# Closing attention with more buffers, a longer lag, and one barrier at each stage's end

## The edit

The close gets four buffers of heads and sums and eight of rows. The bias is added in place in the rows' buffers. Rows of chunks 0 to 7 are loaded with the constants in the stage ahead (2 chunks before), heads and sums of chunks 0 to 3 with `first` (2 before). Add, moments and root move from one step behind the divide to two, offsets and norm from two to three, the store from four to seven. The loops of TensorE, GpSimd and VectorE in the close are written out (peel=NC). In all stages but the last the second barrier is replaced by a count on a semaphore, which the SyncE queue waits for before it loads the constants of the stage after the next one.

```diff
--- before.py
+++ after.py
@@ -49,10 +49,14 @@
     def block(self):
         return self.stack.enter_context(self.nc.Block())
 
-    def close(self, spent):
+    def close(self, spent, cleared):
+
         self.stack.close()
         self.nc.clear_and_free_semaphores(self.sems + spent)
-        self.nc.all_engine_barrier()
+        if cleared:
+            self.nc.gpsimd.sem_inc(cleared, 1)
+        else:
+            self.nc.all_engine_barrier()
 
 
 def nothing(*args):
@@ -72,8 +76,17 @@
     first: Callable = nothing
     finish: Callable = nothing
     parts: int = 1
+    cleared: tuple = ()
+
+    def own(self, eng):
+
+
+
+        if self.cleared:
+            eng.wait_ge(*self.cleared)
 
     def begin(self, eng):
+        self.own(eng)
         for part in range(self.parts):
             self.constants(eng, part)
 
@@ -649,6 +662,7 @@
 
 def attn_close(nc, side, x, heads, recips, proj_wT, proj_b_row, ident, x1):
 
+    H_RING, X_RING = 4, 8
...
-    h = [st.sb(f"h{i}", [P, DC, CH]) for i in range(2)]
-    recip = [st.sb(f"recip{i}", [HA, CH]) for i in range(2)]
-    xr = [st.sb(f"xr{i}", [P, TPC, D]) for i in range(2)]
-    xb = [st.sb(f"xb{i}", [P, TPC, D]) for i in range(2)]
+    h = [st.sb(f"h{i}", [P, DC, CH]) for i in range(H_RING)]
+    recip = [st.sb(f"recip{i}", [HA, CH]) for i in range(H_RING)]
+    xb = [st.sb(f"xb{i}", [P, TPC, D]) for i in range(X_RING)]
     hT = [st.sb(f"hT{i}", [P, DC, CH]) for i in range(2)]
     res = [st.sb(f"res{i}", [P, TPC, D]) for i in range(2)]
     out = [st.sb(f"out{i}", [P, TPC, D]) for i in range(2)]
...
     const_in = st.sem("const_in")
     set_ = st.sem("set")
-    h_in = [st.sem(f"h_in{i}") for i in range(2)]
-    x_in = [st.sem(f"x_in{i}") for i in range(2)]
+    h_in = [st.sem(f"h_in{i}") for i in range(H_RING)]
+    x_in = [st.sem(f"x_in{i}") for i in range(X_RING)]
     spread_done = st.sem("spread_done")
...
-    def load_h(eng, t, k, p):
+    def load_h(eng, t):
+        k, p, n = t // 2, t % 2, t % H_RING
         for g in range(QUADS):
-            eng.dma_start(recip[p][4 * g:4 * g + 4], recips[k, g, p].rearrange("(h r) f -> h (r f)", h=4)
-                          ).then_inc(h_in[p], 16)
-        eng.dma_start(h[p][:], heads[k].rearrange("(c r) n -> r c n", r=P)[:, :, p * CH:(p + 1) * CH]
-                      ).then_inc(h_in[p], 16)
-
-    def load_x(eng, t, p):
-        eng.dma_start(xr[p][:], xc[t]).then_inc(x_in[p], 16)
+            eng.dma_start(recip[n][4 * g:4 * g + 4], recips[k, g, p].rearrange("(h r) f -> h (r f)", h=4)
+                          ).then_inc(h_in[n], 16)
+        eng.dma_start(h[n][:], heads[k].rearrange("(c r) n -> r c n", r=P)[:, :, p * CH:(p + 1) * CH]
+                      ).then_inc(h_in[n], 16)
+
+    def load_x(eng, t):
+        eng.dma_start(xb[t % X_RING][:], xc[t]).then_inc(x_in[t % X_RING], 16)
 
     def constants(eng, part):
         eng.dma_start(w[:], proj_wT.rearrange("(c p) n -> p c n", p=P)).then_inc(const_in, 16)
         eng.dma_start(bias[:], proj_b_row.to_broadcast([P, D])).then_inc(const_in, 16)
         eng.dma_start(idf[:], ident).then_inc(const_in, 16)
-        for t in range(2):
-            load_x(eng, t, t)
+        for t in range(X_RING):
+            load_x(eng, t)
         eng.wait_ge(set_, 2)
         eng.dma_start(x1[:, 0], zero[:]).then_inc(zeros_out, 16)
 
     def first(eng):
-        for t in range(2):
-            load_h(eng, t, 0, t)
+        for t in range(H_RING):
+            load_h(eng, t)
 
     def finish(eng):
         for p in range(2):
@@ -727,17 +741,17 @@
         @blk.sync
         def _(sp):
             def load(t, k, p):
-                if t < 2:
-                    if t == 1:
-                        before.finish(sp)
-                    return
-                sp.wait_ge(hT_done, t * DC + DC)
-                sp.wait_ge(share_mm, t * DC + DC)
-                sp.sem_inc(passed, 1)
-                load_h(sp, t, k, p)
-                sp.wait_ge(xb_done, t + 1)
-                sp.sem_inc(passed, 1)
-                load_x(sp, t, p)
+                if t == 1:
+                    before.finish(sp)
+                if t >= H_RING:
+                    sp.wait_ge(hT_done, (t - H_RING) * DC + 3 * DC)
+                    sp.wait_ge(share_mm, (t - H_RING) * DC + 3 * DC)
+                    sp.sem_inc(passed, 1)
+                    load_h(sp, t)
+                if t >= X_RING:
+                    sp.wait_ge(added, (t - X_RING) * 2 + 6)
+                    sp.sem_inc(passed, 1)
+                    load_x(sp, t)
 
             def store(t, k, p):
                 sp.wait_ge(normed, t * TPC + 3 * TPC)
@@ -746,13 +760,15 @@
                              ).then_inc(stored[p], 16)
 
             def prepare_next(t, k, p):
-                if 2 <= t < 2 + after.parts:
-                    after.constants(sp, t - 2)
+                if t == H_RING:
+                    after.own(sp)
+                if H_RING <= t < H_RING + after.parts:
+                    after.constants(sp, t - H_RING)
                 if t == NC - 1:
                     sp.wait_ge(zeros_out, 16)
                     after.first(sp)
 
-            pipelined(sp, NC, [(load, 0), (prepare_next, 0), (store, 4)], peel=NC)
+            pipelined(sp, NC, [(load, 0), (prepare_next, 0), (store, H_RING + 3)], peel=NC)
 
         @blk.tensor
         def _(pe):
@@ -762,11 +778,12 @@
             pe.wait_ge(spread_done, 1)
 
             def share_out(t, k, p):
-                pe.wait_ge(h_in[p], k * 80 + 80)
+                n = t % H_RING
+                pe.wait_ge(h_in[n], t // H_RING * 80 + 80)
                 for c in range(DC):
                     pe.wait_ge(hT_done, t * DC + c + 1)
                     pe.matmul(share_ps[p][c][:], spread[:, 8 * c:8 * c + 8].rearrange("h x e -> h (x e)"),
-                              recip[p][:], start=True, stop=True).then_inc(share_mm, 1)
+                              recip[n][:], start=True, stop=True).then_inc(share_mm, 1)
 
             def project(t, k, p):
                 pe.wait_ge(hT_done, t * DC + 3 * DC)
@@ -778,7 +795,7 @@
                                            w[:, c], start=(c == 0), stop=(c == DC - 1))
                     mm.then_inc(y_mm, 1)
 
-            pipelined(pe, NC, [(share_out, 0), (project, 1)])
+            pipelined(pe, NC, [(share_out, 0), (project, 1)], peel=NC)
 
         @blk.scalar
         def _(act):
@@ -791,19 +808,18 @@
                     act.activation(out[p][:, a], res[p][:, a], ACT.Identity, bias=offset[p][:, a:a + 1],
                                    scale=rstd[p][:, a:a + 1]).then_inc(normed, 1)
 
-            pipelined(act, NC, [(norm, 2)])
+            pipelined(act, NC, [(norm, 3)])
 
         @blk.gpsimd
         def _(pool):
-            pool.sem_inc(xb_done, 2)
             for p in range(2):
                 pool.sem_inc(stored[p], 16)
             pool.wait_ge(const_in, 48)
 
             def add_bias(t, k, p):
-                pool.wait_ge(x_in[p], k * 16 + 16)
-                pool.wait_ge(added, t * 2 + 2)
-                pool.tensor_tensor(xb[p][:], xr[p][:], bias[:].rearrange("r (a c) -> r a c", a=1
+                n = t % X_RING
+                pool.wait_ge(x_in[n], t // X_RING * 16 + 16)
+                pool.tensor_tensor(xb[n][:], xb[n][:], bias[:].rearrange("r (a c) -> r a c", a=1
                                    ).to_broadcast([P, TPC, D]), ALU.add).then_inc(xb_done, 1)
 
             def root(t, k, p):
@@ -815,7 +831,7 @@
                     before.finish(pool)
                     after.clear(pool)
 
-            pipelined(pool, NC, [(add_bias, 0), (root, 1), (clear_next, 0)])
+            pipelined(pool, NC, [(add_bias, 0), (root, 2), (clear_next, 0)], peel=NC)
 
         @blk.vector
         def _(ve):
@@ -826,18 +842,19 @@
                            ).then_inc(spread_done, 1)
 
             def divide(t, k, p):
-                ve.wait_ge(h_in[p], k * 80 + 80)
+                n = t % H_RING
+                ve.wait_ge(h_in[n], t // H_RING * 80 + 80)
                 ve.wait_ge(y_mm, t * 2 + 2)
                 for c in range(DC):
                     ve.wait_ge(share_mm, t * DC + c + 1 + 2 * DC)
-                    ve.tensor_tensor(hT[p][:, c], h[p][:, c], share_ps[p][c][:], ALU.mult).then_inc(hT_done, 1)
+                    ve.tensor_tensor(hT[p][:, c], h[n][:, c], share_ps[p][c][:], ALU.mult).then_inc(hT_done, 1)
 
             def add(t, k, p):
                 ve.wait_ge(normed, t * TPC + TPC)
                 for j in range(2):
                     ve.wait_ge(y_mm, t * 2 + j + 5)
-                    ve.wait_ge(xb_done, t + 3)
-                    ve.tensor_tensor(res[p][:, 2 * j:2 * j + 2], y_ps[p][j][:], xb[p][:, 2 * j:2 * j + 2], ALU.add
+                    ve.wait_ge(xb_done, t + 1)
+                    ve.tensor_tensor(res[p][:, 2 * j:2 * j + 2], y_ps[p][j][:], xb[t % X_RING][:, 2 * j:2 * j + 2], ALU.add
                                      ).then_inc(added, 1)
 
```

(9 more changed lines are left out.)

## The computation

```python
def _layernorm(x, axis=-1, eps=1e-05):
    m = jnp.mean(x, axis=axis, keepdims=True)
    v = jnp.var(x, axis=axis, keepdims=True)
    return (x - m) / jnp.sqrt(v + eps)

# first sublayer, D = 256, H = 16
attn = jax.nn.softmax(scores, axis=-1)
out = jnp.einsum('bhqk,bhke->bhqe', attn, v)
out = jnp.transpose(out, (0, 2, 1, 3)).reshape(b, s, d)
out = jnp.einsum('bsd,ed->bse', out, proj_w) + proj_b
...
x = _layernorm(x + _L0_attn_ref(x, ...))
x = _layernorm(x + _L0_ffn_ref(x, ...))     # two layers of windowed attention and gated feed-forward
x = _layernorm(x + _L1_attn_ref(x, ...))    # a scan over 64 groups of 16 tokens
x = _layernorm(x + _L1_ffn_ref(x, ...))
```

## Baseline

| | before |
|---|---|
| median of 3 runs | 5778.8 us (5777.32 to 5782.92) |
| profiled execution | 5777.33 us, span 5775.6 us |
| mean granted TensorE clock | 0.975 |
| PE, DVE, ACT, POOL busy, share of the span | 96%, 66%, 55%, 34% |
| close, first work to last norm | 1722.67 to 1834.12 us |
| close, 1735.3 to 1816.0: DMA engines busy | 0.91, 287 GB/s |

### One profiled run, no edit

How to read it: one execution, slowest core, us unless ns; L and a number is a source line. 1 busy time by engine, 2 the same in 40 slices (tenths; PEclk the granted TensorE clock), 3 DMA queues, 4 the chain that set the end, 5 groups by cost and what they waited for, 6 DMA issues and landing times. The chain is left out here.

```text
span 5775.6 us, 122061 instructions
## 1 busy us (share of the span) xinstructions
PE 5547.3 (96%) x34352; PEld 3160.6 (55%) x34352; DVE 3832.2 (66%) x9340; ACT 3164.7 (55%) x7343; POOL 1987.3 (34%) x2319
## 2 busy tenths in 40 slices
PE   8899999999988999999999899999999999999877
PEld 5232232322225666666655566666665556678666
DVE  7888888888846666666332366666644444478787
ACT  2277777777763666666211166666631112267676
POOL 2000000000004666666210166666631210057685
PEclk9799999999998999999999999999999999999898
DMA  7755656555536000100211100000022217765432
GB/s 222 146 79 82 84 83 86 78 78 78 84 50 209 27 30 30 31 30 30 82 54 48 47 28 30 30 30 30 30 77 73 73 56 229 237 224 192 140 112 84
DMA packets 513071, 496.25 MB, mean 86 GB/s; under 512 B 110816, under 2 KB 417344, under 8 KB 512960
## 3 DMA queue, kind: packets, MB, share of 16 engines
q1 hardware_dynamic: 512960, 494.92, 35.8%
HBM read 325.03 MB, written 168.39 MB: 85 GB/s over the span
## 5 line engine op out<-in xcount | busy, mean ns | idle before, releaser
L581 DVE TENSOR_REDUCE co_neg_max<-co_row_ps 128x1 f32<-128x1024 f32 x1024 | 1215.8, 1217 | 189.0 <-PE co_row_ps L466 187.3
L541 ACT ACTIVATE co_probs<-co_col_ps 128x512 f32<-128x512 f32 x2048 | 1117.9, 597 | 361.7 <-PE co_col_ps L483 335.1
L483 PE MATMUL co_col_ps<-co_q,co_k 99*128 99x512 bf16 x2048 | 706.4, 382 | 9.4 <-ACT co_probs L541 6.6
L1223 POOL TENSOR_TENSOR wa_probs<-wa_probs,wa_recip 128x512 f32<-128x512 f32 x512 | 522.0, 1041 | 446.5 <-DVE wa_recip L1266 446.5
L466 PE MATMUL co_row_ps<-co_k,co_q 96*128 96x512 bf16 x2048 | 632.2, 391 | 13.6 <-DVE co_idb L575 6.4
L1254 DVE CUSTOM_DVE_ANT_0 wa_sim<-wa_s_ps,wa_mask 128x256 f32<-128x256 f32 x1024 | 375.7, 414 | 383.5 <-PE wa_s_ps L1088 363.2
L1149 ACT ACTIVATE wa_probs<-wa_sim,wa_low 128x256 f32<-128x256 f32 x1024 | 510.4, 501 | 195.1 <-DVE wa_low L1254 195.1
L483 PEld LDWEIGHTS co_col_ps<-co_q,co_k 99*128 99x128 bf16 x2048 | 195.3, 96 | 656.2 <-ACT co_probs L541 481.2
L494 PE MATMUL co_o_ps<-co_probs,co_v 128*32 128x512 f32 x4096 | 545.5, 605 | 3.4 <-ACT co_probs L541 1.8
L565 POOL COPY co_v<-co_dense 128x512 f32<-128x512 f32 x32 | 19.7, 616 | 1429.3 <-DMA co_dense<-values 1429.3
L1657 DVE SCALAR_TENSOR_TENSOR gf_hg<-gf_a_ps,gf_bias,gf_ge 128x512 f32<-128x512 f32 x160 | 120.1, 750 | 579.3 <-PE gf_a_ps L1509 579.3
(11 more groups left out here) (241 smaller groups left out, 10021.4 us busy)
## 6 DMA issues: line engine op xcount, KB each, us to landing
co_q<-qk_parts SPq DMA_DIRECT2D x384, 128.0 KB, 8.4
co_k<-qk_parts SPq DMA_DIRECT2D x384, 128.0 KB, 11.2
ts_rc<-rec SPq DMA_DIRECT2D x63, 641.0 KB, 4.2
qk_parts<-pj_split SPq DMA_DIRECT2D x48, 512.0 KB, 4.2
rec<-tp_recs SPq DMA_DIRECT2D x16, 1028.0 KB, 5.5
wa_xr<-x SPq DMA_DIRECT2D x128, 128.0 KB, 2.0
x<-wa_out SPq DMA_DIRECT2D x128, 128.0 KB, 1.9
gf_x<-x SPq DMA_DIRECT2D x64, 256.0 KB, 3.3
```

Source lines behind the costliest of these rows:

```text
L483: pe.matmul(col_ps[pos % 3][:], k2[p][0:K2, h, kt * P:(kt + 1) * P], q2[p][0:K2, h, qc * CH:(qc + 1) * CH], start=True, stop=True).then_in ...
L541: act.activation(probs[m % 4][:, h], col_ps[place(m, h) % 3][:], ACT.Exp, scale=float(EA) ** -0.5).then_inc(col_read, 1)
L581: ve.tensor_reduce(neg_max[p][:, u:u + 1], row_ps[u % 2][:].rearrange("r a n -> r (a n)"), AXX, ALU.max, negate=True).then_inc(maxed, 1)
L1223: pool.tensor_tensor(part, part, recip[:, 2 * g:2 * g + 2].rearrange("r (h e) -> r h e", e=1).to_broadcast([P, 2, 2 * WIN]), ALU.mult).the ...
```

## Timing with the edit

About level: a run takes 0.39% less time than it did.

| | before | after |
|---|---|---|
| median | 5778.1 us (6 runs, 5776.6 to 5783.3) | 5756.2 us (6 runs, 5754.5 to 5759.9) |
| ratio | | 0.9961, 95% interval 0.9948 to 0.9973 |
| profiled execution, its span | 5777.3, 5775.6 us | 5759.9, 5758.1 us |
| mean granted TensorE clock | 0.975 | 0.976 |

The kernel is 21.9 us faster by the medians, 0.38%; the forecast was 11 us (8 for the stage ends and 3 for the close). The profiled execution of after is the slowest of its six, so the two traces differ by only 17.5 us.

A forecast was written before the change was run, and what follows sets the result against it. The close was taken as bound by a VectorE and ScalarE ring of 5.72 us a chunk. From 5778.8 us, 3 us for the close and 8 us for nine barriers gave about 5768 us, 5759 to 5777 in 8 cases of 10.

The forecast's parts named there:

- The barriers: At nine stage ends: without the second barrier the next stage's first work starts sooner, worth about 8 us.
- the 0.9 us taken for each of nine ends: Gap between the two barrier releases, read as 1.1, 0.9 and 0.5 us at three ends; taken as 9 x 0.9.
- The pace of a chunk: In the close: a VectorE and ScalarE ring, untouched by the change, takes 5.72 us a chunk, 85.8 us for 15.
- The later start: At the close's start: the first add stands behind chunk 2's divide, near 1738.0, 4.3 us later than before.
- What takes VectorE's waits away: In the close: the add one step further behind the projection removes VectorE's 11.8 us of waits; 7.1 us come back.
- The size of the close: The close gains about 3 us net: 7.1 us given back against a first add 4.3 us later.
- a loss that would stay: Slower case, in the close: the excess over 5.72 is PE's own clock, no 7.1 us return; 5785 us, slower 0.05.
- The loads moved ahead: In attention's core: six row loads at its start and ten more small transfers at its end hide in 1.5 ms.

## Review

### Why the prediction was too small

The main cause of the 21.9 us is the stage ends: with only the second barriers taken out the kernel took 5765.1 us where the kernel before took 5777.0, 11.8 us less. The second is the depth of the heads' buffers in attention's close: with four instead of two it took 5752.4 instead of 5763.3 us, 10.9 us less, of which the longer lag in the changed kernel gives 3.8 back (5756.2). The forecast was 5768 us, from 8 us for the barriers and 3 us for the close, with 5759 as the lowest. The barriers' term was too small, and the mechanism given for the close was wrong.

**The barriers (forecast 8 us, measured 11.8, interval 9.2 to 20.2).** That all engines stand between two releases, and that the next stage's first work starts right behind the second, was right. The step that failed is the 0.9 us taken for each of nine ends. It was read from the first three (0.5, 0.9 and 1.1 us), which clear 1, 3 and 5 ranges of semaphores; the six behind them clear 5 to 8 ranges and took 1.1 to 1.7 us, and the nine sum to 10.9. The gap holds the clearing, range by range behind a drain each, six pairs in 1.1 us at the end of the second windowed attention. With a barrier put back ahead of the clearing instead of behind it, the gaps shrank to 0.3 to 0.4 us, 3.2 us in all: some 7.7 us were clearing in which four engines had no part. That kernel took 5761.7 us, 5.6 more than the changed one; of these, 2.4 are not placed.

**The pace of a chunk (forecast 5.72 us, from a ring in which VectorE's next add waits for ScalarE's norm).** The size was nearly right: adds stand 5.53 to 5.69 us apart in the changed kernel, one pair 5.93, and 5.64 on the mean of 15. The limit is only in part the one named. TensorE, no longer waiting, takes 5.56 us for a chunk without a gap; in the first chunks VectorE waits for it, and for ScalarE only in the later ones.

**The later start (forecast 4.3 us).** Right, a little small: the first add came 11.3 us behind the stage's release before, and 16.0 us after, 4.7 more. With four buffers of heads and the old lags it came 11.7 us behind.

**What takes VectorE's waits away.** The forecast said that putting the add a step further behind the projection does; it named the four buffers of heads and put no time on them. This failed. With four buffers of heads and the old lags VectorE's waits for the projection were 5.3 us instead of 11.8, all of them in the first two chunks, and the kernel took 5752.4 us, 3.8 less than the changed kernel. The waits behind the second chunk were TensorE's lateness, handed on.

In the kernel before TensorE waited for heads in six chunks, 4.3 us in all. A chunk's heads go out in one queue with the stores: SyncE issues them behind the wait for an earlier chunk's norm and behind four loads of sums. For one chunk the buffer was free at 1751.1, the heads were issued at 1753.9, TensorE could have used them at 1758.8 and started at 1759.3. After two of the six waits the projection also took 5.41 instead of 3.72 us. Set back from four buffers of heads to two, with the store and the next stage's constants earlier as they follow from it, the close took 114.6 instead of 105.6 us, and the kernel 5763.3 instead of 5752.4. Loading the rows ahead does not cure it: that kernel had them ahead too. Nor did the written-out loops: with the barriers out, 5765.2 us with them and 5765.1 without. Whether the longer lag would help with two buffers of heads is not measured.

**The size of the close (forecast 3 us, measured 6.8).** With only the close changed the kernel took 5770.2 us instead of 5777.0. The interval of the 6.8 us is 1.7 to 12.1, so the timing alone does not refute the 3. The two traces give 3.7 us (112.5 and 108.8 from release to release), near the forecast, though the cause given was another; that is in part luck. The kernel before may usually do worse than its one profile: three other kernels with two buffers of heads took 114.6, 114.8 and 115.7 us, four with four buffers between 105.6 and 110.1. The times point the same way: 5772.6 to 5786.7 us for the kernel before in 21 runs, and at most 5.6 us between the lowest and highest of each kernel with four buffers. Counted on top of the barriers, from 5765.1 to 5756.2 us, the close is worth some 9 us.

TensorE's clock had been named only as a loss that would stay. In 71.8 us of the close's steady part the granted clock was 0.93 to 0.95 in the four kernels where heads came late, and 0.99 to 1.00 in the four where they did not. In before it was 0.68 during each of the two projections of 5.41 us and 1.00 in the chunk behind the first of them, so the slow ones are that engine at the lower of its two levels, 1.2 GHz, for a part of them. The Trainium skill, page "TensorE: Matmul & The Clock Gate", section "HAM oscillation — how this bites in real kernels", describes a kernel that waits for DMAs between its bursts of matmuls and swings between the two rates. The traces agree in kind, with 5.41 against 3.72 us for the same 16 matmuls; there the waits outlast the bursts, here they are short, 0.2 to 1.4 us beside some 5.6 us of matmuls, and not each of them was followed by a slow projection. Between the kernels with two and with four buffers of heads TensorE's rows differ by 9.9 us over 13 chunks, 4.4 of waits and 4.9 of three slow projections. No run here changes the waits and holds the clock, so that the waits cause the lower clock is likely and not shown.

**The loads moved ahead.** The forecast that they hide in a long stage was right: the core took 1529.4 us before and 1530.0 with six more row loads at its start, and also 1530.0 with only the barriers taken out. Of the ten further transfers at its end, called small, two are heads of 512 KB each; they hid as well.

The Trainium skill, page "Trainium Kernel Development and Optimization", section "Best Practices", advises to double-buffer so that DMA and compute overlap. Here two buffers did overlap them and four gave another 10.9 us (5763.3 against 5752.4): in the chunk above 7.7 us lay between the buffer's release and its next need, and 2.7 us in the queue with 5.4 us from issue to use are more than that.

Of the 21.9 us, the two halves measured alone explain 18.6. The rest is within the intervals, which are 5 to 7 us to each side, and it stays open; against the close alone the changed kernel is 14.0 us faster by the medians of two sets of runs, so the barriers' share is 11.8 us by one pair of kernels and 14.0 by the other.

### What to carry to other kernels

Ask of each wait on the path what its releaser itself waited for: VectorE's longest wait named TensorE, and TensorE's short waits named the load that had to be deepened. Change the depth of a ring and the lag of the work apart from each other, since a lag costs most of a step at the start of each short stage (4.3 us here, where a step is 5.6). A barrier around bookkeeping costs the bookkeeping; sum it over all the stage ends rather than scaling up the shortest ones.

### What the runs showed of the hardware

Waits of TensorE of only 0.2 to 1.4 us for a DMA, five or six in 71.8 us, went with a mean granted clock of 0.93 to 0.95. In before one of them (0.36 us, at 1802.88) stood ahead of the shares whose next projection took 5.41 us; in the kernel with only the barriers out one of 1.34 us was followed by a projection at full pace, 3.72 us. Where TensorE had no such wait its clock stayed at 0.99 or 1.00 over the same stretch.

Clearing a stage's semaphores took GpSimd some 0.2 us a range, of which the clear itself is 0.05 us; with six ranges that is 1.1 us. A barrier of all five engines with nothing inside took 0.3 to 0.4 us.
